# Attention in groups of four batches: tiles of lower and of upper queries

**Profile.** The page is one execution under the profiler, slowest core; times in us unless marked ns, Lnnn a source line. Parts: engine busy times, 40 slices in busy tenths (PEclk is TensorE's granted clock), DMA queues, the critical chain, the costliest instruction groups (busy, mean ns, idle before and its releaser), DMA issues.

```text
span 528.0 us, 11205 instructions
## 1 busy us (share of the span) xinstructions
PE 507.8 (96%) x3332; PEld 403.9 (76%) x3332; DVE 417.3 (79%) x987; ACT 337.3 (64%) x630; POOL 349.7 (66%) x349
## 2 busy tenths in 40 slices
PE   7989999999999999999999999989899999999995
PEld 4757778878877887887788777777688787788884
DVE  5699789789879888887888788965888776775764
ACT  3657667566666666675666667764667666766553
POOL 3646657576576656665764764816888778778884
PEclk9999999999999999999999999999999999999999
DMA  8041011010110110110100002004225144253251
GB/s 269 19 163 34 7 42 31 11 40 1 39 40 0 40 40 0 40 40 0 40 10 29 30 27 101 1 2 161 82 83 161 61 143 128 75 160 101 84 181 40
DMA packets 21005, 33.74 MB, mean 64 GB/s; under 512 B 3891, under 2 KB 8051, under 8 KB 20851
## 3 DMA queue, kind: packets, MB, share of 16 engines
q1 hardware_dynamic: 20080, 31.84, 19.5%
q10 hardware_dynamic: 898, 1.58, 0.9%
HBM read 31.04 MB, written 2.36 MB: 63 GB/s over the span
## 4 chain that ended last, share of the span: by engine, by line
PE 63%; POOL 12%; issue 9%; DVE 8%; ACT 5%; DMA 1%; ACTq 1%; POOLq 0%; DVEq 0%; SPq 0%
PE bank L486 12%; PE bank L488 12%; PE bank L487 12%; PE bank L531 11%; POOL keys L448 9%; PE bank L551 9%; PE bank L540 6%; DVE r_lo L991 3%; POOL r_lo L453 2%; DVE keys L1271 1%; ACT r_hi L797 1%; ACT probs L797 1%; DMA keys<-in_wq 1%; PE bank L575 1%; ACT probs L863 1%
## 5 line engine op out<-in xcount | busy, mean ns | idle before, releaser
L991 DVE TENSOR_TENSOR r_lo<-bank,r_hi 128x512 fp32r<-128x512 f32 (+1 forms) x135 | 84.4, 684 | 39.6 <-ACT r_hi L797 37.2
L385 POOL TENSOR_TENSOR probs<-probs,inv 128x512 f32<-128x512 f32 x63 | 64.9, 1050 | 73.1 <-DVE inv L1081 73.1
L448 POOL TENSOR_TENSOR keys<-keys 128x512 f32<-128x512 f32 x64 | 88.3, 1386 | 29.4 <-DVE keys L1271 27.2
L797 ACT ACTIVATE r_hi<-bank 128x512 fp32r<-128x512 f32 (+1 forms) x135 | 70.0, 603 | 52.3 <-PE bank L551 52.3
L377 POOL TENSOR_TENSOR probs<-probs,row_max 128x512 f32<-128x512 f32 x60 | 62.6, 1044 | 39.1 <-DVE row_max L1069 39.1
L486 PE MATMUL bank<-ct_hi,m_hi 128*128 128x256 f32 x256 | 76.0, 297 | 2.3 <-DVE m_lo L991 1.7
L797 ACT ACTIVATE keys<-bank 128x512 f32<-128x512 f32 x128 | 72.7, 590 | 8.3 <-PE bank L488 6.6
L486 PE MATMUL bank<-r_hi,b_hi 128*128 128x256 f32 x256 | 72.9, 285 | 0.1
L487 PE MATMUL bank<-r_hi,b_lo 128*128 128x256 f32 x256 | 72.4, 283 | 0.0
L488 PE MATMUL bank<-r_lo,b_hi 128*128 128x256 f32 x256 | 72.3, 283 | 0.0
L488 PE MATMUL bank<-ct_lo,m_hi 128*128 128x256 f32 x256 | 72.2, 282 | 0.0
(11 more groups left out here) (148 smaller groups left out, 1230.5 us busy)
## 6 DMA issues: line engine op xcount, KB each, us to landing
keys<-routes SPq DMA_DIRECT2D x128, 128.0 KB, 2.9
craw<-in_ctx SPq DMA_DIRECT2D x32, 128.0 KB, 2.8
ctr<-in_ctx_t SPq DMA_DIRECT2D x16, 128.0 KB, 2.2
xt<-in_x_t SPq DMA_DIRECT2D x16, 128.0 KB, 2.3
out_x<-craw SPq DMA_DIRECT2D x8, 256.0 KB, 2.9
xall<-in_x SPq DMA_DIRECT2D x1, 1536.0 KB, 7.2
keys<-in_w_gate SPq DMA_DIRECT2D x1, 576.0 KB, 3.5
keys<-in_wq SPq DMA_DIRECT2D x2, 256.0 KB, 4.0
```

Of the source, the lines that this page charges most:

```text
L385: nc.gpsimd.tensor_tensor(part, part, inv[:, 8 * half:8 * half + 8].unsqueeze(2).to_broadcast([P, 8, SEQ]), ALU.mult).then_inc(probs_made, 1)
L448: nc.gpsimd.tensor_tensor(at, at, ring[:, n, :], ALU.mult).then_inc(scaled, 1)
L797: copy = lambda dst, src: nc.scalar.activation(dst, src, ACT.Copy)
L991: sub = lambda dst, a, b: nc.vector.tensor_tensor(dst, a, b, ALU.subtract)
```

**Starting point.**

| | before |
|---|---|
| median of 3 runs | 529.51 us (529.46 to 529.92) |
| profiled execution, its own time | 529.75 us |
| span of its profile | 528.0 us |
| PE busy | 507.8 us (96%) |
| DVE busy | 417.3 us (79%) |
| POOL busy | 349.7 us (66%) |
| ACT busy | 337.3 us (64%) |
| PE busy in 140 to 320 us of the span | 180.0 of 180 us |

**Computes.**

```python
x = x + xattn(layernorm(x), ctx, ctx)      # x, ctx: (64, 64, 128)
x = x + moe(layernorm(x))                  # 16 experts of width 64, top 2, and a shared one

def xattn(query, key, value):
    q, k, v = (query @ Wq.T, key @ Wk.T, value @ Wv.T)       # each (batch, seq, 16 heads, 64)
    weights = einsum('bqhd,bkhd->bhqk', q, k) / sqrt(64)
    weights += where(mask, 0, -inf)[:, None, None, :] + triu(-inf, k=1)   # a query sees keys up to its own
    out = einsum('bhqk,bkhd->bqhd', softmax(weights), v)
    return out @ Wo.T + bo
```

**Patch.** A group is still four batches and two tiles, but the first tile now holds queries 0 to 31 of all four batches and the second queries 32 to 63. The rows of x are laid out so on the host, and the output is put back there. Lower queries are scored against 32 keys, upper ones against 64, so a lower tile has one half of 512 scores in a row where it had two; the columns beyond key 32 of its probabilities are zero from the start. Scores take four products, each into 32 partitions, in place of two into 64. The turned probabilities of both tiles are kept for two groups, and a context product takes the 64 queries of one batch out of both. A body is now a lower and an upper slot for each of its two groups. The lower slot has the scores of the upper tile, the turns, six key products, and the context products of batches 2 and 3 of the group before; the upper slot has the scores of the next lower tile, the turns, two key products, all sixteen heads of the group before, and the context products of batches 0 and 1. The results of the context products are kept for one group instead of two, and the experts' inputs have a place of their own.

```diff
-        key_bank = [bank[2], bank[3], bank[4], bank[2]]
-        pv_bank = [bank[0:2], bank[3:5]]
+        key_bank = [bank[2], bank[6], bank[2], bank[3], bank[4], bank[2], bank[6], bank[2]]
+        pv_bank = [bank[0:2], bank[3:5], bank[0:2], bank[3:5]]
...
-        r_hi = sb("r_hi", [P, 2, HEADS, GT], F32R)
-        r_lo = sb("r_lo", [P, 2, HEADS, GT], F32R)
-        pt_hi = sb("pt_hi", [P, 8, P], F32R)
-        pt_lo = sb("pt_lo", [P, 8, P], F32R)
+        r_hi = sb("r_hi", [P, HEADS, GT], F32R)
+        r_lo = sb("r_lo", [P, HEADS, GT], F32R)
+        x2_hi = sb("x2_hi", [P, 2, 4 * P], F32R)
+        x2_lo = sb("x2_lo", [P, 2, 4 * P], F32R)
+        pt_hi = sb("pt_hi", [P, 8, 2, 2, P], F32R)
+        pt_lo = sb("pt_lo", [P, 8, 2, 2, P], F32R)
...
+        def nth(group, r, half=0):
+            return 3 * group + (2 + half if r else 1)
+        def probs_part(r, half):
+            if r == 0:
+                return probs[:, 0, :, 0:HALF], slice(0, HEADS)
+            return probs[:, 1, 8 * half:8 * half + 8, :], slice(8 * half, 8 * half + 8)
...
+            def causal_tiles():
+                step(nc.gpsimd.memset(tri_low[:], 0.0))
+                step(nc.gpsimd.memset(tri_up[:], 0.0))
+                for k, (tri, width) in enumerate(((tri_low, HALF), (tri_up, SEQ))):
+                    for b in range(4):
+                        rows = tri[b * HALF:(b + 1) * HALF, :]
+                        nc.gpsimd.affine_select(out=rows, in_=rows, compare_op=ALU.is_ge, fill=MASKED, base=HALF * k,
+                                                pattern=[[-1, width]], channel_multiplier=1).then_inc(consts_made, 1)
+                        pool.wait_ge(consts_made, 4 * k + b + 3)
+                nc.gpsimd.memset(probs[:, 0, :, HALF:SEQ], 0.0).then_inc(zero_made, 1)
+                pool.wait_ge(zero_made, 3)
...
-            def scores(pair, s, mask_too=False):
-                parity, r = s // 2, s % 2
-                for half in range(2):
-                    at_least(pe, masked, 2 * (pair - 1) + half + 1)
+            def scores(group, parity, r, mask_too=False):
+                for half in range(1 + r):
+                    if r == 0:
+                        at_least(pe, masked, 3 * group - 1)
+                    else:
+                        at_least(pe, masked, 3 * group + 1 - half)
                     if mask_too:
                         nc.tensor.matmul(score_bank[half][:], ident_b[:],
-                                         maskb[:, bass.ds(pair, 1), :].to_broadcast([P, 8, SEQ]),
+                                         mask_up[:, bass.ds(group, 1), :].to_broadcast([P, 8, SEQ]),
                                          start=True, stop=False)
-                    for b in range(2):
-                        col = r * P + b * SEQ
-                        last = nc.tensor.matmul(score_bank[half][b * SEQ:(b + 1) * SEQ, :],
-                                                xt[:, parity, col:col + SEQ],
-                                                keys[:, parity, 8 * half:8 * half + 8, col:col + SEQ],
+                    for b in range(4):
+                        queries, first_key = r * P + b * HALF, b * SEQ
+                        part = (keys[:, parity, :, first_key:first_key + HALF] if r == 0 else
+                                keys[:, parity, 8 * half:8 * half + 8, first_key:first_key + SEQ])
+                        last = nc.tensor.matmul(score_bank[half][b * HALF:(b + 1) * HALF, :],
+                                                xt[:, parity, queries:queries + HALF], part,
                                                 start=not mask_too, stop=True)
                     last.then_inc(scores_done, 1)
...
-            def probs_by_ctx(s, b):
-                parity, r = s // 2, s % 2
+            def probs_by_ctx(parity, b):
                 for part in range(3):
                     w = c_lo if part == 1 else c_hi
                     m = pt_lo if part == 2 else pt_hi
                     for h2 in range(2):
                         rows = slice(h2 * SEQ, (h2 + 1) * SEQ)
-                        last = nc.tensor.matmul(pv_bank[b][h2][:], w[rows, parity, 2 * r + b, :],
-                                                m[rows, :, b * SEQ:(b + 1) * SEQ],
+                        last = nc.tensor.matmul(pv_bank[b][h2][:], w[rows, parity, b, :],
+                                                m[rows, :, parity, :, b * HALF:(b + 1) * HALF],
                                                 start=(part == 0), stop=(part == 2))
                         if part == 2:
                             last.then_inc(pv_done, 1)
...
+            def lower_slot(i, parity, first, last):
+                group = 2 * i + parity
+                start_up, last_group = first and parity == 0, last and parity == 1
+                if start_up:
+                    pe.wait_ge(mask_made, 2)
+                elif not last_group:
+                    pe.wait_ge(keys_copied, 8 * group + 10)
+                scores(group, parity, 1, last_group)
+                if start_up:
+                    pe.wait_ge(zero_made, 3)
+                    pe.wait_ge(mask_made, 3)
+                else:
+                    pe.wait_ge(r_lo_made, 8 * group - 7)
+                pe.wait_ge(probs_made, nth(group, 0))
+                turn_probs(0, 0)
+                if not start_up:
+                    pe.wait_ge(r_lo_made, 8 * group - 6)
+                turn_probs(0, 1)
+                if not first:
+                    turn_attn(group - 2, acc[:, GT:2 * GT])
+                if not last_group:
+                    if not start_up:
+                        project_keys(1 - parity, 2, key_bank[2])
+                        pe.wait_ge(r_lo_made, 8 * group - 5)
+                        project_keys(1 - parity, 3, key_bank[3])
+                    pe.wait_ge(b_lo_made, 3) if start_up else pe.wait_ge(r_lo_made, 8 * group - 4)
+                    project_keys(1 - parity, 4, key_bank[4])
+                    if not start_up:
+                        pe.wait_ge(keys_copied, 8 * group + 11)
+                    project_keys(1 - parity, 5, key_bank[5])
+                    pe.wait_ge(masked, nth(group, 1, 1))
+                    project_keys(1 - parity, 6, key_bank[6])
+                if last_group:
+                    logits(0, key_bank[0])
+                if not last_group:
+                    pe.wait_ge(keys_copied, 8 * group + 14)
+                    project_keys(1 - parity, 7, key_bank[7])
+                if not start_up:
+                    pe.wait_ge(pt_lo_made, 4 * group + 2)
+                    probs_by_ctx(1 - parity, 2)
+                    if not last_group:
+                        pe.wait_ge(keys_copied, 8 * group + 13)
+                    pe.wait_ge(r_lo_made, 8 * group - 4)
+                    probs_by_ctx(1 - parity, 3)
+            def upper_slot(i, parity, first, last):
+                group = 2 * i + parity
+                last_group = last and parity == 1
+                start_up = first and parity == 0
+                def sum_heads():
+                    pe.wait_ge(r_lo_made, 8 * group)
+                    at_least(pe, attn_copied, group - 1)
+                    at_least(pe, x2_made, group - 1)
+                    add_heads(range(HEADS))
+                if not last_group:
+                    pe.wait_ge(xt_landed[1 - parity], 16 * (i + parity + 1))
+                    pe.wait_ge(keys_copied, 8 * group + 16)
+                    scores(group + 1, 1 - parity, 0)
+                else:
+                    sum_heads()
+                    pe.wait_ge(masked, 3 * GROUPS)
+                    turn_x2(1, x2_bank, xn2)
+                if start_up:
+                    pe.wait_ge(pt_lo_made, 4 * group + 2)
+                else:
+                    pe.wait_ge(r_lo_made, 8 * group - 3)
+                pe.wait_ge(probs_made, nth(group, 1, 0))
+                turn_probs(1, 0)
+                if not start_up:
+                    pe.wait_ge(r_lo_made, 8 * group - 2)
+                if last_group:
+                    pe.wait_ge(probs_late, 1)
+                else:
+                    pe.wait_ge(probs_made, nth(group, 1, 1))
+                turn_probs(1, 1)
+                if not last:
+                    pe.wait_ge(ct_lo_made, group + 3)
+                    project_keys(parity, 0, key_bank[0])
+                    project_keys(parity, 1, key_bank[1])
+                if last and not last_group:
+                    turn_x2(0, key_bank[0], xn2_first)
+                if not start_up and not last_group:
+                    sum_heads()
+                pe.wait_ge(pt_lo_made, 4 * group + 4)
+                pe.wait_ge(ctx_lo_made, group + 1)
+                probs_by_ctx(parity, 0)
+                probs_by_ctx(parity, 1)
+                if last_group:
+                    turn_attn(group - 1, acc[:, GT:2 * GT])
+                    pe.wait_ge(r_lo_made, 8 * group + 2)
+                    probs_by_ctx(parity, 2)
```

(174 more changed lines are left out.)

372 lines of the change are left out of this document (95 added, 277 removed).

**Estimate beforehand.** TensorE was taken as the bound where the change acts. To 529.5 us the prediction added 4 us, from 2 to 3 us in the loop and 1 to 2 us at the start, giving 533.5 us, range 519 to 548.

**Effect.** Slower: a run takes 2.5% more time than it did.

| | before | after |
|---|---|---|
| median of the timed runs | 529.62 us (529.46 to 529.92) | 543.16 us (542.31 to 543.42) |
| ratio, 95% interval | | 1.0249 (1.0234 to 1.0264) |
| span of the profiled execution | 528.0 us | 541.7 us |
| PE busy | 507.8 us | 500.5 us |
| DVE busy | 417.3 us | 384.9 us |

The change makes the kernel 13.5 us slower. Every engine is busy for a shorter time than before; what has grown is the time in which TensorE waits, from 20.2 to 41.2 us (span less busy time).

A forecast was written before the change was run, and what follows sets the result against it.

The forecast's parts named there:

- The narrow scores overlap: Scores in the loop: four narrow products overlap, three rounds instead of four, about 0.9 us less per group, 19.75 us.
- The rival on the slow side: Scores in the loop: narrow products overlap no further than two, 1.7 us more a group, about 550 us; slower overall 0.57.
- The wait for the copy: Lower slot: last key product waits for ScalarE's copy behind the second exponential, TensorE idle 0.8 to 1.2 us a group.
- That this wait is the only one: Loop: no TensorE wait but the copy's was counted; with the copy in time, 0.9 us stay saved in every group.
- The strongest way to the other side: Loop: VectorE begins the softmax earlier, the copy is in time, 0.9 us a group stay saved, 516 us; faster overall 0.34.
- the sum over the whole kernel: Whole kernel: 529.5 + 4 = 533.5 us, from 2 to 3 us in the loop and 1 to 2 us at the start.
- The price of the start: Start of the kernel: six more selections and three fills on GpSimd add an estimated 1 to 2 us.

**Why the prediction was right in its direction and too small in its size.**

**The main cause.** The new order takes 7.3 us of work from TensorE (busy 500.5 us instead of 507.8) and makes it wait 21.0 us longer (41.2 us instead of 20.2). Half of the added waiting, 10.5 us, lies in the loop, where TensorE waited for nothing before: in every group the last key product waits about 0.8 us for a bank, because on ScalarE the copy that frees it stands behind an exponential, and that exponential waits for the second shift of the same softmax. Just behind that wait lies a second one of almost the same length, for the split context, which on GpSimd stands behind the normalisation. With the exponential alone put behind the copy the kernel took 543.7 us, no less than the 543.2 us after the change. With both orders turned round (the exponential behind the copy, the split ahead of the normalisation), and nothing else, it took 532.3 us, 10.9 us less. That is more than the loop had lost against the kernel before, since the same two orders also let the shorter scores come through: a group takes 20.65 us before the change, 20.98 us after it and 20.22 us with both orders turned round. Of the other half, 7.4 us lie at the end of the attention stage and 3.1 us at the start. With the order of the last lower slot changed as well the kernel took 529.0 us, 3.3 us less again, of which the traces place 2.2 us between the last scores and the experts; it was then no slower than before the change.

**The narrow scores overlap: right.** The prediction took it that four products of 32 queries run side by side as two of 64 did, three rounds instead of four. Scores of a group take 2.85 us instead of 3.74, 0.9 us less, as forecast. "TensorEngine Tiling (Array Packing)" of the Trainium skill, in its section "Theoretical Speedup", gives up to 4 times for a dimension of 32 and up to 2 times for one of 64; here a round of four products went from 1.87 us with 64 queries each to 1.00 us with 32, so on this point the trace agrees. The rival on the slow side, products that do not overlap beyond two, is ruled out by the same 1.00 us. It was also priced too low: from a spacing of 0.43 us that no row shows (1.87 us for four products is 0.47 us each) it had 1.7 us a group, which in 14 to 16 groups comes to 553 to 557 us, not 550, and outside the stated range.

**The wait for the copy: right.** From the order of ScalarE's work the prediction had TensorE ready for the last key product 6.7 us after the scores began and the bank free after 7.5 to 7.9 us. The product ahead ends after 6.7 us and the last key product begins after 7.5. The wait is 0.81 us, and 1.1 us are lost with the restart (20.98 us measured, 19.9 us if the products of a group are added up alone). The group was forecast at 20.55 to 20.95 us and takes 20.98, just above that.

**That this wait is the only one: assumed, and wrong.** The strongest way to the other side was that the copy comes in time and the 0.9 us stay saved, 516 us. With the exponential behind the copy and nothing else the copy came earlier, the lower slot shrank from 10.08 to 9.38 us, and the kernel still took 543.7 us, as the upper slot then waited for the split. It needed the split as well, and even then 532.3 us, because half of the saving was still lost in the loop (20.22 us a group instead of 19.75) and because of the ends.

**The step that failed: the sum over the whole kernel, which put the end of the attention stage at nothing.** It was written as 529.5 us plus 2 to 3 us in the loop plus 1 to 2 us at the start. The loop came out somewhat larger: 3.5 us over the thirteen groups between the fifth and the next to last tile. The price of the start, for GpSimd's selections and fills, was an estimate that no row gave. They took 3.5 us more on GpSimd than before (4.3 against 0.8 us), but were done ahead of a transfer that GpSimd then still awaited for 1.0 us; the fifth tile was reached 3.8 us earlier than before, with an estimated 4.5 us of work put off, so that the start cost at most about 0.7 us, less than forecast. The end cost what was missing: from the scores of the next to last tile to the experts TensorE needs 38.6 us instead of 25.9, 12.7 us more, of which the work put off is 4.5 us and the other 8.2 us are loss. There the last group has no key products to fill the waits, all sixteen heads of the group before must be added in one go, and their inputs are copied out behind a softmax, a layer norm and two weight copies: waits of 1.65, 3.68, 1.57 and 1.0 us, and about 1.5 us more of slow clock. The experts' stage took 1.4 us more on top, with TensorE idle as long as before and its granted clock at 0.99. The change moved work out of the start and into the end, and the prediction read the new program only for its steady state. The 8.2 us of the end are most of the 9.7 us by which 533.5 was too low.

**What stays open.** With both orders turned round a group takes 0.43 us less than before the change, yet the kernel takes 2.5 us longer than before; about 8 us then lie outside the loop, of which the order of the last lower slot gave 3.3 back. The stretch from the next to last tile to the experts is as long with both orders turned round as without them (38.6 us), so the loop and the end are separate costs. How the rest of the end is shared within the chain of turns and context products in the last slot, and what the first group, with fewer products to fill it, costs, was read from the traces and not tried by itself. Nor was the split ahead of the normalisation run alone; that it would give nothing is argued from the trace after the change, in which TensorE waits for the copy and not for the split. The experts' stage took between 178.4 and 181.0 us in the profiles of the seven kernels with the new order, in which that part is the same, so its 1.4 us are not put down to the change.

**What to carry to other kernels.**

When TensorE is the bound and work is taken from it, look next at the ring (a chain of waits that comes back to its start one round later) that closes once it is no longer the bound: for each wait that the new program adds, follow the engine named back through its own order of work, and ask which piece there has nothing to do with the wait. Two rings of nearly equal length hide each other, so one edit that "should" help and does nothing proves little: here the later exponential alone gave nothing (543.7 against 543.2 us), and 10.9 us came with the split moved as well; look in its trace for where the same wait went. And a software pipeline is three programs, not one: sum the first and the last round as carefully as the loop, above all the last round, where the filler work has run out (8.2 us of the 13.5 here).

**What the runs showed of the hardware.**

- Four float32 products with 32 columns of weights each, over 512 columns, took 1.00 us together, and four with 64 took 1.87 us.
- 0.72 us of extra products in each of 14 groups of the loop cost no measurable time (543.38 against 543.16 us) where TensorE waited at that place anyway.
- In the kernel with both the loop's and the end's order changed, behind a wait of 2.49 us, with twelve context products and a wait of 0.56 us ahead of it, the granted clock of TensorE fell to its lower level: the products came every 0.21 instead of 0.12 us, for about 3.3 us. Before the change the longest wait near that place, 1.21 us, was followed by products at full speed. The clock row of the profile, in tenths of full speed, hardly shows it; the spacing of the products does. The section "Part 1: The HAM clock gate" of the Trainium skill's "TensorE: Matmul & The Clock Gate" says that the default state is throttled and that activity releases the throttle, with 1.2 and 2.4 GHz as the two levels; the two spacings here, 1.8 to 1, are near the factor of two between them.
